# Moving one pair sum from VectorE to POOL, and spreading the convolution over four slots

## What was changed

POOL adds states 14 and 15 to 12 and 13 at the end of slot 15 of the scan's own round, where VectorE did it at slot 0 of the next; VectorE's second quad sum waits for POOL by a new semaphore. The eight parts of the convolution are put two in each of slots 14, 15, 0 and 1, where it was three, two and three in slots 14, 15 and 0; the two of slot 1 come ahead of the slot's other work.

```diff
-        CONV_AT = (14, 14, 14, 15, 15, 16, 16, 16)
+        CONV_AT = (14, 14, 15, 15, 16, 16, 17, 17)
@@ TensorE, body
                     if st[SCAN] is None and n == 2:
                         experts(st, n)
+                    if n == 1 and st[FRONT] is not None:
+                        for part, slot in enumerate(CONV_AT):
+                            if slot == NS + 1:
+                                product(st, "conv", st[FRONT], part)
                     for k, (name, slots, stage, *_) in enumerate(turns):
                         for part, slot in enumerate(slots):
                             b = st[stage] if slot < NS else st[stage + 1]
-                            if slot % NS == n and b is not None:
+                            if slot % NS == n and b is not None and slot != NS + 1:
@@ VectorE
             def sum_pairs(b, q):
                 a = 4 * q
                 dve.wait_ge(hC_done, b * NS + 4 * q + 4)
-                if q == 2:
-                    dve.wait_ge(quad_added[1], 16 * added(b))
+                dve.wait_ge(quad_added[1], 16 * added(b))
                 nc.vector.tensor_tensor(hC[:, a:a + 2, 0:length(b)], hC[:, a:a + 2, 0:length(b)], hC[:, a + 2:a + 4, 0:length(b)], ALU.add).then_inc(quad_done, 1)

             def sum_quad(b, q):
                 a = 4 * q
-                dve.wait_ge(quad_done, 2 * added(b) + q - 3)
+                dve.wait_ge(quad_done if q == 2 else last_done, added(b))
@@ VectorE, body, slot 0
                         sum_quad(middle, 2)
                         sum_total(middle, 2)
-                        sum_pairs(middle, 3)
                         sum_quad(middle, 3)
                         sum_total(middle, 3)
@@ POOL, body
                     if n == 15 and middle is not None:
                         invert(3, middle)
+                    if n == 15 and scan is not None and scan >= PE_SUMMED:
+                        pool.wait_ge(hC_done, scan * NS + NS)
+                        nc.gpsimd.tensor_tensor(hC[:, 12:14, 0:length(scan)], hC[:, 12:14, 0:length(scan)],
+                                                hC[:, 14:16, 0:length(scan)], ALU.add).then_inc(last_done, 1)
```

More of the change, by code:

```diff
@@ L189, in mamba_moe @@
         sum_mm = sem("sum_mm")
+        last_done = sem("last_done")
         yg_done, out_mm, x1_done, xb_done, xx_done = sem("yg_done"), sem("out_mm"), sem("x1_done"), sem("xb_done"), sem("xx_done")
```

## The program it belongs to

```python
xc = silu(sum(xp[:, k:k + T, :] * conv_w[:, k] for k in range(8)) + conv_b)
h = h * dA_t + dBx_t                       # one step in time, 16 states a channel
y = einsum('bdn,bn->bd', h, C_t)           # the sum over the 16 states
y = (ys + xc * D_param) * silu(z)
x = x + einsum('btd,ed->bte', y, out_proj_w)
```

## The kernel as it stood

| | |
|---|---|
| time, median of 3 | 514.2 us (513.58 to 520.03) |
| profiled execution, its own time | 515.29 us |
| its span in the trace | 513.5 us |
| PE busy | 443.1 us, 86% |
| PEld busy | 339.3 us, 66% |
| ACT busy | 410.3 us, 80% |
| DVE busy | 403.3 us, 79% |
| POOL busy | 362.1 us, 71% |
| granted clock of TensorE, mean | 0.985 |
| chain that ended last | PE 46%, ACT 23%, DVE 17%, issue 8%, POOL 4% |

### Profiler output for the unedited kernel

How to read it: one execution, slowest core, us unless ns; L and a number is a source line. 1 busy time by engine, 2 the same in 40 slices (tenths; PEclk the granted TensorE clock), 3 DMA queues, 4 the chain that set the end, 5 groups by cost and what they waited for, 6 DMA issues and landing times.

```text
span 513.5 us, 8093 instructions
## 1 busy us (share of the span) xinstructions
PE 443.1 (86%) x2549; PEld 339.3 (66%) x2549; DVE 403.3 (79%) x827; ACT 410.3 (80%) x787; POOL 362.1 (71%) x405
## 2 busy tenths in 40 slices
PE   0769688699799979998899889978998998999996
PEld 0545244346568866886578667966797687888885
DVE  2456897697998899989997999899989759866331
ACT  2499778487999879986999699869896978876673
POOL 3456886968699489966797599769976865765121
PEclk9999989899999999998999999999999999999999
DMA  7643232044036321735056506650543253050000
GB/s 235 208 173 159 110 138 82 4 163 164 2 70 179 142 105 29 196 114 179 4 163 165 184 2 165 167 185 3 133 114 103 34 127 107 26 81 1 22 11 10
DMA packets 20235, 54.69 MB, mean 107 GB/s; under 512 B 1985, under 2 KB 13809, under 8 KB 15073
## 3 DMA queue, kind: packets, MB, share of 16 engines
q1 hardware_dynamic: 16640, 41.60, 22.4%
q0 software_dynamic: 3552, 12.58, 12.5%
HBM read 39.24 MB, written 2.36 MB: 81 GB/s over the span
## 4 chain that ended last, share of the span: by engine, by line
PE 46%; ACT 23%; DVE 17%; issue 8%; POOL 4%; SPq 1%; DMA 1%; POOLq 0%; DVEq 0%; ACTq 0%
PE pO L476 13%; PE pH L466 10%; ACT dA L547 6%; PE pG L401 6%; PE pG L422 5%; PE pG L430 4%; DVE hs L865 3%; ACT hm L599 2%; PE pH L444 2%; DVE pBC L753 2%; ACT L547 2%; PE pBC L433 2%; ACT xn L554 2%; POOL hC L993 2%; ACT L680 2%
## 5 line engine op out<-in xcount | busy, mean ns | idle before, releaser
L993 POOL TENSOR_TENSOR hC<-hs,hC 128x512 f32<-128x512 f32 (+1 forms) x144 | 172.6, 1216 | 51.7 <-DVE hs L865 51.6
L865 DVE TENSOR_TENSOR_SCAN hs<-dA,pBC 128x512 f32<-128x512 f32 (+1 forms) x128 | 146.2, 1142 | 0.3
L476 PEld LDWEIGHTS pO<-m2w,hm 128*128 128x128 f32 x1024 | 122.2, 192 | 12.9 <-issue 11.2
L476 PE MATMUL pO<-m2w,hm 128*128 128x128 f32 x1024 | 127.3, 276 | 2.1 <-ACT ym L567 1.5
L466 PE MATMUL pH<-x3T,m1wp 128*128 128x512 f32 (+1 forms) x432 | 112.2, 395 | 10.1 <-ACT hm L599 10.1
L753 DVE TENSOR_TENSOR pBC<-u,pBC 128x512 f32<-128x512 f32 (+1 forms) x144 | 90.1, 627 | 29.3 <-PE pBC L433 29.1
L599 ACT ACTIVATE hm<-pH 128x512 f32<-128x512 f32 (+1 forms) x144 | 72.5, 548 | 29.7 <-PE pH L466 28.4
L466 PEld LDWEIGHTS pH<-x3T,m1wp 128*128 128x128 f32 x432 | 73.9, 191 | 29.6 <-ACT hm L599 12.6
L547 ACT ACTIVATE dA<-delta,negA 128x512 f32<-128x512 f32 (+1 forms) x144 | 84.5, 667 | 0.2
L433 PE MATMUL pBC<-bc,sel 96*128 96x512 bf16 (+1 forms) x144 | 52.7, 368 | 21.9 <-DVE hs L865 20.3
L973 POOL TENSOR_TENSOR xs<-xs,ym 128x512 f32<-128x512 f32 (+1 forms) x36 | 44.6, 1239 | 29.3 <-DVE ym L837 29.3
(11 more groups left out here) (109 smaller groups left out, 643.6 us busy)
## 6 DMA issues: line engine op xcount, KB each, us to landing
hC<-crows SPq DMA_DIRECT2D x28, 1024.0 KB, 4.6
hC<-hC POOLq DMA_DIRECT2D x10, 1024.0 KB, 6.9
hC<-crows SPq DMA_DIRECT2D x8, 512.0 KB, 3.8
hC<-hC POOLq DMA_DIRECT2D x4, 512.0 KB, 5.2
out<-xs SPq DMA_DIRECT2D x7, 256.0 KB, 5.3
hid<-in_moe_w SPq DMA_DIRECT2D x1, 1024.0 KB, 6.3
m2w<-in_moe_w SPq DMA_DIRECT2D x1, 1024.0 KB, 6.8
xs<-in_x SPq DMA_DIRECT2D x2, 256.0 KB, 3.2
```

The source lines that it names most:

```text
L476: last = nc.tensor.matmul(tok(pO, j), hm[:, (e % 2) * FE + f, j * P:(j + 1) * P], m2w[:, e, f, :], start=(f == 0), stop=(f == FE - 1))
L865: nc.vector.tensor_tensor_scan(hs[:, n % R_H, 0:length(scan)], dA[:, n, 0:length(scan)], wide(B_bank(scan, n), scan), carry[:, n:n + 1] if ...
L993: nc.gpsimd.tensor_tensor(hC[:, n, 0:length(scan)], hs[:, n % R_H, 0:length(scan)], hC[:, n, 0:length(scan)], ALU.mult).then_inc(hC_done, 1)
```

## A guess before measuring

TensorE and VectorE take turns in holding the loop; 1.9 us at five full boundaries and 2 x 1 at half ones make 11.5 us at most, a third given back, about 7 us: 507.5 us, between 502.5 and 513.5.

## Timing with the edit

Change in run time: +1.0%.

The kernel after takes 520.98 us (median of 18 runs, 519.62 to 523.11) where the kernel before takes 515.34 us beside it (median of 18, 512.47 to 520.16). The ratio is 1.0101, with a 95% interval of 1.0076 to 1.0127: slower by about 1%, and outside the range that was given.

The account below looks back on a forecast made before the run.

Parts of the forecast that it names:

- the stretch that was to lose 1.21 us: VectorE at the start of a round, from weighing an expert product to ysum; the pair sum of 1.21 us leaves it.
- The convolution as priced: Slot 14 loses three matmuls, so VectorE's weighing comes about 0.7 us earlier; six in slot 1 fill TensorE's 1.85 us idle.
- VectorE's 1.21 us as saved in full: Between the two halves of the ysum sum, VectorE loses the pair sum of 1.21 us and hardly waits for the pairs.
- The price on POOL: The pair sum should take about 2.5 us on POOL and fit into 4.4 us of idle time there.
- That ysum would find POOL free: At the boundary of rounds, POOL would be done with the pair sum when ysum comes, so ysum finds it free.
- the two gains: Convolution, about 0.7 us, and VectorE's pair sum, 1.21 us: together x3T and ysum about 1.9 us earlier at a boundary.
- The wait that was to vanish: TensorE's idle time early in a round, 1.66 us for the scan and 0.19 us for x3T; about 1.9 us gained.
- The rival that was named: POOL's 2.5 us delay products, VectorE's remaining pair sum slows, convolution delays x3T: 0.5 us lost a round, 517 us; no separate chance.

## Looking back

### Why the prediction was wrong

**The main cause.** POOL's pair sum of 2.4 us reads SBUF just when VectorE runs its chain of sums with two SBUF inputs, and such a sum stands still until POOL's instruction has ended. The pair sum also pushes POOL's next two instructions, which do the same, further into that chain. VectorE's quad sums went from 0.68 and 0.69 us to 2.00 and 1.76, so the stretch that was to lose 1.21 us grew from 6.01 to 7.13. With the pair sum cut to 8 columns, everything else as in the change, that stretch took 5.13 us and the kernel 504.84 us in place of 520.98 (ratios to the kernel before 0.9795 and 1.0101).

**The convolution as priced: right in kind, a little large.** Three matmuls fewer in the round's slot 14 were to bring the next round's start 0.7 us earlier, and the two parts in slot 1 to go into TensorE's idle time. Counted from the convolution in slot 14, VectorE's weighing did come 0.71 us earlier (281.23 less 274.64, where it was 282.13 less 274.83). With the new places of the convolution alone a round took 52.5 us in place of 53.05, 0.55 us less, TensorE's wait went from 1.66 to 1.07 us, and the kernel took 508.86 us, ratio 0.9883. About half of this gain of 1.2% is the clock, by estimate: idle matmuls in TensorE's waits, and no other change, took 0.6% off the kernel before.

**The step that failed: VectorE's 1.21 us as saved in full.** The prediction took the pair sum's 1.21 us off VectorE, fitted its 2.5 us into POOL's idle time of 4.4 us, and charged VectorE nothing for it beyond hardly any wait for the pairs, as if a queue with a gap made the work free. The price on POOL was right, 2.40 us measured, and POOL's gap did hold it: at the boundary shown POOL still idled 1.36 us before the ysum product. But the two engines don't run such instructions side by side. The trace of before showed it: the ysum sum at 283.89 took 1.67 us, and ended at 285.56, 0.55 us after POOL's bias sum had ended at 285.01, where the next sums of that size took 0.69. The prediction read past this line. With the pair sum on POOL alone, at most 0.17 us of the 1.21 was left at each of three boundaries, at the next two VectorE's stretch grew by 0.9 us, and the kernel took 517.03 us, ratio 1.0055. That ysum would find POOL free held at four of the five full boundaries; at the fifth the out product waited 0.69 us for POOL's product of ysum with the gate, where it had waited 0.30 us for x3T.

**Adding the two gains: wrong.** Together they were 1.9 us a boundary in the sum. At the full clock, a round from out product to out product took 53.05 us before, 52.5 with the convolution alone, 52.86 with the pair sum alone, and 53.47 with both. With the pair sum alone, POOL starts it 1.35 us ahead of VectorE's weighing (279.32 and 280.67), and it is over before the quad sum is issued. With both, it starts 0.08 us behind the weighing (281.31 and 281.23). Half of this shift is the convolution, which brings the weighing 0.7 us forward. The other half is on POOL: VectorE's first pair sum now runs to 279.90 across POOL's inverse root, one of whose instructions takes 1.06 us in place of 0.19.

**TensorE's clock: not in the sum at all.** The wait that was to vanish grew from 1.66 to 1.99 us, and the granted clock fell behind it, to a mean of 0.57 over four microseconds. One boundary of five was slow in the trace of before, four in that of after. Against the same rounds with idle matmuls in the waits, the rounds behind the four took 2.4, 2.6, 0.8 and 1.4 us longer (56.05 against 53.67 for the first). With those idle matmuls in the kernel after, the clock stayed at 1.00 at all five boundaries and the kernel took 513.30 us, ratio 0.9975. The same in the kernel before gave 511.89 us, ratio 0.9940. So of the 5.2 us that the change costs (1.01% of 515.34), about 1.8 remain with the waits filled, which is mostly the collision less what the convolution gains, and about 3.4 are the clock's, which the longer waits set off. This split is an estimate, from two comparisons of which each has an interval of some 0.4 to 0.5% in width, so the 1.8 us can be anything from about 0 to 3.5. That there are two levels, 1.2 and 2.4 GHz, is in the Trainium skill, "TensorE: Matmul & The Clock Gate", section "What's actually happening"; the windows with 1.00 and with 0.57, a mixture, agree.

**The rival that was named.** It had VectorE's remaining pair sum run slower beside POOL's work, each round lose 0.5 us, and the kernel take 517 us. It was right that VectorE is slowed by POOL's work, and near in size at the full clock, where a round lost 0.42 us. But it named the wrong instructions: the remaining pair sum took 1.24 us in place of 1.22, and the quad sums behind it were held. What a longer wait does to the clock was not in it.

**What stays open.** The round that ends at the first of these boundaries took 54.55 us after and 54.43 with the waits filled, against 53.05 before. It goes with a low clock early in that round: the mean from 134 to 142 us was 0.57 to 0.59 in all four kernels with POOL's pair sum, the one cut to 8 columns among them, and in each this round took 0.8 to 1.1 us longer than a later one without a slow stretch. With the pair sum on VectorE the mean there was 1.00 (kernel before), 0.89 (convolution alone) and 0.79 (kernel before with filled waits), and the round took as long as the next, within 0.05 us. So it is not POOL's 2.4 us of work; what sets it off no run isolates. Nor was a place for POOL's pair sum tried in which VectorE has no sums to run.

### What to carry to other kernels

Moving an elementwise sum from VectorE to POOL is no move to another resource if VectorE's instructions at that time read two SBUF tensors: look up what VectorE runs there, and whether any of it ends about half a microsecond after a POOL instruction. Two gains that are each read from the same wait should be tried one at a time, since one may bring the other into a collision. And if TensorE's wait grows by some tenths of a microsecond, compare the granted clock behind it before looking for anything else.

### What the runs showed of the hardware that was not expected

- Of waits on TensorE of about 1.5 to 2.8 us, some have a slow stretch behind them and some of the same length have none: 1.67 us had one in the kernel before and 1.66 had none; 2.00 us had one at 181.21 and none at 237.26 in the kernel after; 2.83 had none with the pair sum alone. Over the traces, at the five full boundaries, two of nine waits of 1.49 to 1.91 us had one, and five of seven of 1.99 to 2.83 us (counting 1.30 and 0.69 us close together as one). The longer waits had it more often, and length alone does not decide.
- The blocked instruction is recorded as busy from when it was issued: DVE's 410.3 us after the change are longer than its 403.3 before although it does less.
- Blocking goes both ways. In the kernel after, a POOL instruction on 128x4 elements took 1.06 us in place of 0.19 while VectorE ran a sum of two SBUF tensors, and ended 0.06 us after it.
